# Decay tables, token splits and output weights prepared pair by pair; the last sums on TensorE; the last tiles in four banks

**Profile.** How to read it: one execution, slowest core, us unless ns; L and a number is a source line. 1 busy time by engine, 2 the same in 40 slices (tenths; PEclk the granted TensorE clock), 3 DMA queues, 4 the chain that set the end, 5 groups by cost and what they waited for, 6 DMA issues and landing times.

```text
span 1011.5 us, 18559 instructions
## 1 busy us (share of the span) xinstructions
PE 950.8 (94%) x6528; PEld 883.4 (87%) x6528; DVE 668.3 (66%) x1206; ACT 475.7 (47%) x885; POOL 489.1 (48%) x412
## 2 busy tenths in 40 slices
PE   5799999999999999999999999989999999999970
PEld 4699999988999888999988997779999999999960
DVE  3855554688755679756789758885656665566554
ACT  3454543343333343343343345736666665666523
POOL 5776663444423455423555335602536554465463
PEclk9999999999999999999999999999999999999995
DMA  7747666666346355357364443710432423333054
GB/s 237 242 157 249 218 238 228 217 196 229 126 147 207 125 174 172 125 178 257 122 199 141 132 167 125 245 53 20 140 109 97 141 88 122 116 99 112 19 183 168
DMA packets 90509, 159.66 MB, mean 158 GB/s; under 512 B 9246, under 2 KB 41282, under 8 KB 90434
## 3 DMA queue, kind: packets, MB, share of 16 engines
q1 hardware_dynamic: 83842, 138.58, 42.0%
q0 software_dynamic: 6592, 20.08, 5.7%
HBM read 113.91 MB, written 45.76 MB: 158 GB/s over the span
## 4 chain that ended last, share of the span: by engine, by line
PE 78%; DVE 10%; POOL 4%; issue 3%; DMA 2%; ACT 1%; SPq 1%; DVEq 0%; POOLq 0%; ACTq 0%
PE proj_ps L856 22%; PE y_ps L1064 12%; PE val_ps L868 8%; PE y_ps L903 7%; PE proj_ps L1057 7%; PE mixed_ps L890 5%; PE score_ps L880 4%; PE mixed_ps L1057 4%; PE score_ps L1057 4%; PE val_ps L1064 2%; PE turn_ps L917 2%; POOL gated L728 1%; DVE den L1467 1%; POOL slot_rows L680 1%; DVE gated L1392 1%
## 5 line engine op out<-in xcount | busy, mean ns | idle before, releaser
L856 PE MATMUL proj_ps<-x,w_both 128*128 128x512 f32 x1152 | 294.9, 400 | 10.7 <-DVE x L1589 8.9
L856 PEld LDWEIGHTS proj_ps<-x,w_both 128*128 128x128 f32 x1152 | 208.5, 190 | 49.0 <-DVE x L1589 8.9
L725 POOL TENSOR_TENSOR sq_sum<-sq_sum,square 128x512 f32<-128x512 f32 x64 | 83.5, 1305 | 262.5 <-ACT square L1156 262.1
L1706 DVE TENSOR_TENSOR hid<-full,hid 128x320 fp32r<-128x320 f32 (+1 forms) x160 | 110.3, 702 | 97.5 <-ACT hid L1322 96.7
L1064 PE MATMUL y_ps<-w_p,hid 128*128 128x256 f32 x1152 | 151.7, 283 | 4.6 <-DVE hid L1706 4.6
L1064 PEld LDWEIGHTS y_ps<-w_p,hid 128*128 128x128 f32 x1152 | 146.3, 191 | 8.3 <-issue 6.0
L706 POOL TENSOR_TENSOR w_p<-w_stage,w_p 128x512 fp32r<-128x512 f32 x72 | 97.6, 1366 | 105.4 <-ACT w_p L1195 64.4
L1150 ACT ACTIVATE tanh_qk<-proj_ps 128x512 f32<-128x512 f32 x128 | 76.4, 597 | 113.5 <-PE proj_ps L856 113.5
L903 PE MATMUL y_ps<-wo_both,gated 128*128 128x256 f32 (+1 forms) x768 | 106.5, 288 | 3.9 <-POOL gated L728 3.8
L903 PEld LDWEIGHTS y_ps<-wo_both,gated 128*128 128x128 f32 x768 | 97.8, 190 | 10.6 <-POOL gated L728 6.1
L868 PE MATMUL val_ps<-w_both,x 128*128 128x256 f32 x768 | 103.7, 284 | 3.0 <-DVE v_sb L1374 2.9
(11 more groups left out here) (250 smaller groups left out, 1519.4 us busy)
## 6 DMA issues: line engine op xcount, KB each, us to landing
w_both<-w_parts SPq DMA_DIRECT2D x72, 512.0 KB, 4.5
w_stage<-in_w SPq DMA_DIRECT2D x36, 512.0 KB, 4.2
w_parts<-w_both SPq DMA_DIRECT2D x24, 512.0 KB, 4.6
w_both<-w_parts SPq DMA_DIRECT2D x48, 256.0 KB, 3.3
wo_both<-wo_parts SPq DMA_DIRECT2D x24, 512.0 KB, 5.3
w_stage<-in_wp SPq DMA_DIRECT2D x24, 256.0 KB, 4.7
slot_rows<-init_row POOLq DMA_DIRECT2D x8, 650.0 KB, 5.1
rows_in<-slot_rows SPq DMA_DIRECT2D x8, 650.0 KB, 4.1
```

The source lines that it names most:

```text
L856: m = nc.tensor.matmul(proj_ps[bank][:], w_slot[i][:, a:a + HD], x_parts[g][k][:, c, :], start=(n == 0), stop=(n == len(products) - 1))
L1706: v.tensor_tensor(rest, full[k % 4][:, 0:cols.stop - cols.start], lead.bitcast(F32), ALU.subtract) .then_inc(s["hid_rest"], 1)
```

**Timings so far.**

| | before |
|---|---|
| median of 3 runs | 1014.7 us (1013.66 to 1015.82) |
| the profiled execution's own time | 1013.36 us |
| its span | 1011.5 us |
| PE (TensorE matmul) busy | 950.8 us, 94% |
| VectorE / ScalarE / GpSimd busy | 668.3 / 475.7 / 489.1 us |
| PE busy in 60 to 80 us | 20.00 of 20 us |
| first / last matmul | starts at 8.92 us / ends at 980.63 us |
| GpSimd's last addition of expert rows (line 824) | 975.89 to 978.29 us, before its first indirect store of the last expert |
| SPq's first load of the last expert's rows | 987.80 us |
| the first of these additions on VectorE (line 1806) | 991.81 us |
| last store issued | 1008.44 us |

**Computes.**

```python
x = layernorm(x + attn(x))          # decayed linear attention, 16 heads of 128, blocks of 32, gated, RMS norm
x = layernorm(x + wkv(x, ctx))      # a scan over 128 time steps, per channel
x = layernorm(x + ffn(x))           # 8 experts of width 1024, two per token, capacity 320, and a shared expert
```

**Patch.**

- Start: the first tokens are loaded and split in two halves, the first half ahead of the weights; 14 matmuls of zeros run on TensorE before the first projection.
- First group: the decay tables are made two heads at a time, one pair ahead; the tokens of groups 1 to 3 are split in pairs 1 to 4; the constants are made in pairs 5 and 6. The loops of ScalarE, VectorE and GpSimd over the pairs are written out. The output weights of pair 0 are prepared inside pair 0, those of the next pair at the end of each pair, and their store and load stand last in SyncE's list.
- Last expert: its five tiles lie in four banks and each is signalled alone; the held products of tiles 0 and 1 run ahead of the last unit's hidden rows.
- End: GpSimd adds the last group's parts after the sends, VectorE adds the base of groups 1 to 3 after the sends; for these groups TensorE adds the last expert's rows through an identity matrix into PSUM. Of the last group ScalarE and VectorE each scale half, and each half is stored alone.

```diff
-            sp.dma_start(x_stage[0][:], xT[0].rearrange("p c t -> p (c t)")).then_inc(s["x0_ld"], 16)
+            def first_tokens(c):
+                sp.dma_start(x_stage[0][:, c * GT:(c + 1) * GT], xT[0][:, c, :]).then_inc(s[f"x0_ld{c}"], 16)
+            first_tokens(0)
             piece("qk0", 0)
+            first_tokens(1)
...
-            pe.wait_ge(s["x_split"], 1)
+            pe.wait_ge(s["pool_const"], 2)
+            for _ in range(14):
+                nc.tensor.matmul(score_ps[:], zeros_b[:, 0:P], zeros_b[:], start=True, stop=True)
...
 # ScalarE, first group (GpSimd and VectorE alike)
-            pair(0, 0, other_decays, PIECES)
-            with act.Fori(1, NP - 2) as hp:
-                pair(0, hp, lambda place: None, PIECES)
+            for hp in range(NP):
+                def next_decays(place):
+                    if hp == place == 0:
+                        lead_wo(0, stored=False)
+                    if place == 1 and hp < NP - 1:
+                        decays(range(2 * hp + 2, 2 * hp + 4))
...
 # VectorE, pair
                 mask(it, hp, 0)
-                if split_out:
-                    scale_wo(it + 1, hp + 1)
                 mixing(0)
...
                 gate(it, 1)
+                if split_out:
+                    scale_wo(it + 1, hp + 1)
                 mixing(3)
...
 # TensorE, last expert
+        last_accs = [y_ps[:, 0, :], y_ps[:, 2, :], val_ps[:, 0, :], turn_ps[:, 0:C], y_ps[:, 1, :]]
...
+                if at == NB - 1 and u == UNITS - 1:
+                    rested(pe, ready[0] - 1)
+                    for j in range(ntiles(at)):
+                        if j == ST - 1:
+                            pe.wait_ge(s["down_evac"], TILES[at] + 1)
+                        if j != 1:
+                            for tile in (0, 1) if j == 0 else (j,):
+                                for before in range(held, 0, -1):
+                                    hid_products(n - before, tile)
+                        if j == 0:
+                            rested(pe, ready[-1])
+                        hid_products(n, j).then_inc(s["tile_done"], 1)
+                    return
...
 # TensorE, end
+            for g in range(1, NG):
+                for h in range(HALF):
+                    if g == 1 and h == 0:
+                        pe.wait_ge(s["gelu_done"], len(RESTS))
+                    if g == NG - 1 and h == 0:
+                        pe.wait_ge(s["down_evac"], TILES[NB])
+                    pe.wait_ge(s["base_added"], g + 1)
+                    nc.tensor.matmul(total_bank(g, h), ident[:], parts[g][1][:, h * HALF:(h + 1) * HALF, :], start=True, stop=False)
+            for g in range(1, NG):
+                pe.wait_ge(s[f"last_ld{g}"], 16)
+                for h in range(HALF):
+                    m = nc.tensor.matmul(total_bank(g, h), ident[:], parts[g][0][:, h * HALF:(h + 1) * HALF, :], start=False, stop=True)
+                m.then_inc(s["summed"], 1)
...
 # GpSimd, end
-            for g in range(NG):
+            for g in range(NG - 1):
                 add_parts(g)
             send(E - 1)
+            g_.memset(zero[:], 0.0).then_inc(s["last_rows_sent"], 1)
+            add_parts(NG - 1)
...
 # VectorE, end
+            add_base(0)
             evac(NB - 1)
-            for g in range(NG):
+            dve.wait_ge(s["last_rows_sent"], 1)
+            for g in range(1, NG):
                 add_base(g)
 
             for g in range(NG):
                 first, second = parts[g]
-                dve.wait_ge(s["base_added"], g + 1)
-                dve.wait_ge(s[f"last_ld{g}"], 16)
-                link(v.tensor_tensor(second, first, second, ALU.add))
+                if g == 0:
+                    dve.wait_ge(s["base_added"], g + 1)
+                    dve.wait_ge(s[f"last_ld{g}"], 16)
+                    link(v.tensor_tensor(second, first, second, ALU.add))
+                else:
+                    dve.wait_ge(s["summed"], g)
                 for b in range(GB):
-                    m = v.bn_stats(end_stats[:, g * GB + b, :], second[:, b, :])
+                    m = v.bn_stats(end_stats[:, g * GB + b, :], total_of(g, b))
```

More of the change, by code:

```diff
@@ L259, in decoder_layer @@
         s = {n: sem(n) for n in (
-            "slope_ld const_ld dve_const act_const pool_const x0_ld x_ld w_qk0 w_v w_g0 w_qk1 w_g1 w_wo "
+            "slope_ld const_ld dve_const act_const pool_const x0_ld0 x0_ld1 x_ld w_qk0 w_v w_g0 w_qk1 w_g1 w_wo "
             "st_qk0 st_g0 st_v st_qk1 st_g1 st_wo in_qk0 in_g0 in_v in_qk1 in_g1 in_wo "
@@ L273, in decoder_layer @@
             "low_rest wu_lead wu_done sign_done meta_done combined out_ld0 out_ld1 out_ld2 out_ld3 parts_added base_added "
-            "last_sent last_ld0 last_ld1 last_ld2 last_ld3 sum_done out_st "
+            "last_sent tile_done last_rows_sent summed rest_shifted last_ld0 last_ld1 last_ld2 last_ld3 sum_done out_st "
             "dve_chain pool_chain dve_waits pe_waits pool_waits sp_waits ").split()}
@@ L367, in turned_slots, with total_of, total_bank, acc @@
             return to[:, :, 4 * P:SLOTS], turn_ps[:, 0:CC * P].rearrange("p (c t) -> p c t", c=CC)
+        def total_of(g, b):
+            if g == 0:
+                return parts[g][1][:, b, :]
+            if g == NG - 1:
+                return y_ps[:, b, :]
+            bank = [proj_ps, (score_ps, mixed_ps)][g - 1][b // 2]
+            return bank[:, b % 2 * C:(b % 2 + 1) * C]
+        HALF = GB // 2
+        def total_bank(g, h):
+            if g == NG - 1:
+                return y_ps[:, h * HALF:(h + 1) * HALF, :]
+            return [proj_ps, (score_ps, mixed_ps)][g - 1][h][:].rearrange("p (b c) -> p b c", c=C)
         accs = [y_ps[:, j, :] for j in range(GB)] + [val_ps[:, 0, :]]
+        last_accs = [y_ps[:, 0, :], y_ps[:, 2, :], val_ps[:, 0, :], turn_ps[:, 0:C], y_ps[:, 1, :]]
+        def acc(at, j):
+            return (last_accs if at == NB - 1 else accs)[j]
         block = ctx.enter_context(nc.Block())
@@ L437, in stores @@
                     piece("qk0", hp + 2)
+                wait_apart(sp, s["wo_split"], hp + 1, s["sp_waits"])
+                store_wo(hp)
+                if raw:
+                    load_wo(hp + 1)
             def in_g0_v_wo(it, hp):
@@ L586, in _ @@
                 sp.dma_start(parts[g][0], last_out.rearrange("(g b p) c -> g p b c", g=NG, p=P)[g]).then_inc(s[f"last_ld{g}"], 16)
-            for g in range(NG):
+            for g in range(NG - 1):
                 sp.wait_ge(s["sum_done"], g + 1)
                 sp.dma_start(out[g], parts[g][0]).then_inc(s["out_st"], 16)
-            sp.wait_ge(s["out_st"], 16 * NG)
+            ends = parts[NG - 1][0]
+            sp.wait_ge(s["rest_shifted"], 1)
+            sp.dma_start(out[NG - 1][:, HALF:GB, :], ends[:, HALF:GB, :]).then_inc(s["out_st"], 16)
+            sp.wait_ge(s["sum_done"], NG)
+            sp.dma_start(out[NG - 1][:, 0:HALF, :], ends[:, 0:HALF, :]).then_inc(s["out_st"], 16)
+            sp.wait_ge(s["out_st"], 16 * (NG + 1))
         @block.gpsimd
@@ L732, in pair @@
                             split_rest(piece_n + 2 * r + i, name)
-                    if r == 0 and split_out:
+                    if r == 1 and split_out:
                         split_wo(g * NP + hp + 1)
@@ L742, in _ @@
             zero_sums(0)
[L743 to L747, removed]
+            for hp in range(NP):
+                def next_decays(place):
+                    if hp == place == 0:
+                        split_wo(0)
+                    if place == 1 and hp < NP - 1:
+                        cut_decays(hp + 2, slice(2 * hp + 2, 2 * hp + 4))
+                names = PIECES if hp < NP - 2 else ("g0", "v", "qk1", "g1") if hp < NP - 1 else ()
+                pair(0, hp, next_decays, names, hp < NP - 1)
             def group(g, first_batch, ahead=False):
@@ L848, in _, with project @@
             products = [(c, i, k) for c in range(CC) for i, k in ((0, 0), (0, 1), (1, 0))]
-            def project(bank, used, name, g, j=0):
+            def project(bank, used, name, g, j=0, halves=False):
                 pe.wait_ge(s[f"proj{bank}_free"], ONE + used)
@@ L855, in project @@
                     a = PIECES[name][0] + (j * CC + c) * HD
+                    if halves and (i, k) == (0, 0):
+                        pe.wait_ge(s["x_split"], c + 1)
                     m = nc.tensor.matmul(proj_ps[bank][:], w_slot[i][:, a:a + HD],
@@ L984, in first_qk @@
                     weights("qk0", it, loaded)
-                project(j, 3 * it, "qk0", g, j)
+                project(j, 3 * it, "qk0", g, j, halves=(j == 0 and not loaded and type(it) is int and it == 0))
             def pair(g, hp, last, mixing, first=False, start=False, loaded=True):
@@ L1027, in _ @@
                 pair(0, hp, False, nothing, loaded=False)
-            pe.wait_ge(s["x_split"], NG)
+            pe.wait_ge(s["x_split"], NG + 1)
             pair(0, NP - 1, True, nothing, loaded=False)
@@ L1063, in hid_products @@
```

(81 more changed lines are left out.)

7 lines of the change are left out of this document (removed).

**Effect.** New time over old: 0.9846, so faster.

| | before | after |
|---|---|---|
| median | 1014.18 us (1013.56 to 1015.82, 4 runs) | 999.3 us (997.62 to 999.9, 4 runs) |
| ratio after / before | | 0.9846, 95% interval 0.983 to 0.9862 |
| profiled execution, its span | 1013.36, 1011.5 us | 999.01, 997.0 us |
| first projection starts, its twelve matmuls take | 8.92, 4.85 us | 7.17, 3.02 us |
| second half of the values of pair 1 starts | 45.20 us | 33.53 us |

A forecast was written before the change was run, and what follows sets the result against it. TensorE was taken to bound the kernel from 60 us to its last matmul, leaving its late start, early gaps and tail to gain from. 1014.7 - 10 (start) - 7.7 (tail) = 997 us, range 991 to 1004.

The forecast's parts named there:

- The later groups and experts keep their pace: Middle of the kernel: the later groups and the experts keep their work and their pace; no gain or loss counted.
- Most of the gaps of the start go: TensorE's idle 8.5 us between 20 and 60 us: spreading preparations over eight pairs removes 6 to 8 us.
- The first projections start about 1 us sooner: Kernel start: tokens in halves let the first twelve projection matmuls, begun at 8.92 us, begin about 1 us sooner.
- The zeros take off nearly 2 us: First twelve projection matmuls, 4.85 us: zeros before them take off nearly 2 us, as the same work later takes about 2.9.
- The start's total of 10 us: Start of the kernel: fewer TensorE gaps, earlier first projections and the zeros together gain 10 us.
- The last expert's sends land 4 us earlier: Tail: the last send, begun at 984.58 us, lands 4 us earlier with GpSimd's last addition behind it and VectorE silent.
- Moving the last sums to TensorE brings 1.7 us: Tail: three additions leaving VectorE save up to 3.7 us; twelve identity products on TensorE cost 2 us.
- Halving the last scaling and store gives 1 us: End of the kernel: halving the last scaling and store gives 1 us.
- The sum: Whole kernel: 1014.7 - 10 - 7.7 = 997 us, the tail put at 7 to 8 us together.
- The strongest way to a slower kernel: Output weights lengthen seven pairs by 2 us, identity products take 21 us at half clock: 1018 us; chance of slower 0.02.

**Why the prediction came out as it did.**

**The main cause.** The kernel got 14.9 us faster (1014.18 to 999.3), and the largest part comes from spreading the decay tables, token splits and constants over the pairs of the first group. Put back into pair 0 of the changed kernel, they cost 8.5 us (1007.78); done alone in the kernel before, they bring 7.4 us, 4.5 to 10.4 by the interval (5.4 by the two profiled spans). They had kept VectorE busy in and behind pair 0 while the next pair's values waited for it, and TensorE waited for these. Which of the three kinds of preparation counts most, no run separates. The new place of the output weights is next: put back, it costs 3.5 us (1002.75). The tail gives 3.1 us in the trace.

**The later groups and experts keep their pace: right.** From the second values of pair 1 to the last up-projection the kernel takes 925.1 us before and 925.4 after.

**Most of the gaps of the start go, 6 to 8 us of the 8.5 counted: right.** TensorE's idle time between 20 and 60 us fell from 8.4 to 1.1 us. That every preparation costs just the gap it stands in front of was too simple. With the preparations back in the changed kernel the gap at the values was 5.3 us, in place of 2.7 in the kernel before, and 1.9 us more went by matmuls at a lower granted clock behind it (0.87 and 0.90 in the two windows).

**The first projections start about 1 us sooner: low.** They start 1.75 us sooner, at 7.17 us; what they wait for is no longer the tokens but GpSimd's split of the first weights.

**The zeros take off nearly 2 us: this step missed in its worth.** The twelve matmuls did fall from 4.85 to 3.02 us. By the Trainium skill (TensorE: Matmul & The Clock Gate, What's actually happening) the array is throttled by default and activity releases it; the trace agrees, as the same work takes 4.73 us without the zeros. But the kernel without them is only 0.8 us slower by medians with overlapping ranges, and 25 us later its TensorE is only 0.16 us behind. Pair 0 then waits on ScalarE and VectorE anyway, and the matmul time is taken back there. The start's total of 10 us was near (11.4 at the last up-projection) since the earlier start and the output weights gave more.

**The last expert's sends land 4 us earlier: nearly right.** The load of the rows leaves 3.6 us sooner, counted from the last up-projection. In the traces 1.6 us of it is the first send's earlier start and 2.0 us the last two sends, 0.97 us each in place of 1.98 and 1.97 beside VectorE's additions.

**Moving the last sums to TensorE brings 1.7 us (3.7 off VectorE, 2 back on TensorE): wrong in sign.** The stretch from the load of the rows to the last variance grew by 1.2 us, from 16.87 to 18.11. The term mis-sized is the 2 us: the prediction had priced one product at both clock levels, 0.89 and 1.8 us, but charged 2 us for all twelve. What they met: VectorE's base addition, on which they wait, took 3.36 us beside GpSimd's addition in place of 1.21; TensorE had been idle for 8 us, and its first products ran at the lower clock; and the twelve form one line of 13 us, at whose first sum VectorE waited 4.5 us. The clock was the part that decided: with 36 matmuls of zeros run on TensorE through that idle stretch the kernel took 995.77 us, 3.5 less, and the stretch took 15.39 us, 1.5 less than in the kernel before, near the 1.7 that the prediction had hoped for. With the sums back on VectorE it took 997.27 us, 2.0 less by medians whose ranges overlap. The added wait beside GpSimd was not tried by itself; but in the run without the zeros at the start another addition of the same shape met one of GpSimd's by chance and took 3.42 us, where the kernel after has 1.21.

**Halving the last scaling and store gives 1 us: nearly right,** 0.76 us from the last variance to the end by the two traces; no run tried it by itself.

**The sum.** The terms given for the tail, 4 + 3.7 - 2 + 1, make 6.7 us, and 7.7 was written and used; added rightly the forecast would have been 998 us. Measured were 999.3, as the start gave over 1 us more than forecast (11.4 for 10) and the tail over 3 us less than its terms (3.1 for 6.7). That the forecast of 997 us came near is in part luck: the step of the sums on TensorE was wrong in sign, and the start's surplus made up for some of it.

**The strongest way to a slower kernel** was that output weights prepared at each pair's end lengthen the line to the next pair's values, and that all twelve identity products run at half clock. The first did not come to pass: TensorE is busy without a break from 40 to 120 us. The second happened in part: the first three products ran at the lower clock, not all twelve.

**What to carry to other kernels.**

Preparation that later work needs belongs just ahead of that work, in the idle time of its engine, and not in the prologue; here that was worth more than all the changes of the tail (5.4 to 8.5 us against 3.1). A gap in the trace can be less than what its cause holds back: here the gap of 2.7 us at the values became 5.3 when the same work was put back, and matmuls behind it took 1.9 us more at a lower clock. Before small sums are moved to an idle TensorE, price them at the clock that it will have after the idle stretch, or keep it at work through that stretch, and look at what they wait for.

**What was not expected of the hardware.**

- The granted clock in the windows of the kernel before reads 1.00 for 0 to 20 us, although its first twelve matmuls took 4.85 us and twelve later ones 2.91. The durations show the slow start, the column does not.
- With the output weights put back, gaps of 2.12 and 2.15 us, 6.6 us from end to end, went with a granted clock of 0.83 and a mixing of 2.04 us in place of 1.05. In the kernel before, gaps of 1.86 and 2.68 us, 4.4 us from end to end, left the windows at 1.00. And one and the same gap of 1.80 us near 664 us was followed by six matmuls of 1.64 us together in the kernel after (window 1.00), and of 2.64 us in the one without zeros (window 0.83). So these runs give no length of a gap that is safe.
- The identity products of the tail began at 975.2 us, behind an idle stretch of 8 us, at the lower level: the first two took 3.75 us, the third still 1.91 us, the fourth 1.07 us from 980.46 us on.
- In the kernel before GpSimd's fourth and fifth send took 1.98 and 1.97 us while VectorE added; without these additions each takes 0.97.
- GpSimd's inverse root of 128 x 4 values took 1.01 us alone and 1.92 us while VectorE added 128 x 1024.
